# Turning 24 of the 64 output pieces with transposing transfers instead of on TensorE

### What does this kernel compute?

```
xn = layernorm(x)                                # L0_attn_x, [8, 2048, 2048] float32
h  = layernorm(xn) * ln1_w + ln1_b
h  = (h @ in_w + in_b).reshape(B, T, 16, 128)
y  = ssm_heads(h, A, Bm, Cm, Dm)                 # a linear recurrence per head
a  = xn + (y @ out_w + out_b)
m  = layernorm(a) * ln2_w + ln2_b
a  = a + gelu(m @ w1 + b1) @ w2 + b2             # hidden size 8192
r  = sum over the top 2 of 8 experts of combine * (xn @ Wa @ Wb)    # rank 128
out = x + a + r
```

### What was edited?

Pieces 8 to 31 (24 of 64) are no longer turned by TensorE. SyncE issues three groups of four transposing transfers (after pieces 7, 10 and 13 are finished), each 128 partitions by 1024 bf16, from four rows of R into the lower halves of four rows whose pieces are done; each group after the first waits for the one ahead of it. `finish` reads the turned bf16 data from bufA and waits on `tl0`. In units 64 to 71 three pieces are finished per unit instead of two, and units 72 to 75 finish none. The reloads of the parked half of R are issued after pieces 15 (two of the four), 23 and 31 in place of after 7, 15, 23 and 31.

```
--- before.py
+++ after.py
@@ -234,10 +234,14 @@
 
 def pieces_in(u):
 
-    if 58 <= u < 62:
+    if 58 <= u < 60:
         return {4: u - 58}
-    if 62 <= u < 76:
-        return {1: 2 * u - 120, 4: 2 * u - 119}
+    if 60 <= u < 63:
+        return {1: 2 * u - 118, 4: 2 * u - 117}
+    if 64 <= u < 72:
+        return {j: 3 * u - 184 + n for n, j in enumerate((1, 4, 5))}
+    if 72 <= u < 76:
+        return {}
     if 122 <= u < 126:
         return {j: 4 * u - 456 + n for n, j in enumerate((1, 2, 4, 5))}
     if u == 126:
@@ -719,6 +723,18 @@
 
         return ((0, 0), (0, 2), (1, 4), (1, 6), (0, 4), (0, 6), (1, 0), (1, 2))[n - 56]
 
+    def by_dma(n):
+        return 8 <= n < 32
+
+    def quad(q):
+
+        return [2 * q, 2 * q + 1, 2 * q + 8, 2 * q + 9]
+
+    def turned_by_dma(n):
+
+        return bass.AP(bufA, 2 * (n // 8 - 1) * D + n % 8 * 128,
+                       [[NT * D, 128], [8 * D, 2], [D, 2], [1, 128]])
+
     def piece(t, n):
 
         if n >= 56:
@@ -856,13 +872,22 @@
                 e.wait_ge(s[f"qo{(n - 2) % 4}"], 16 * ((n - 2) // 4 + 1))
                 e.dma_start(out=two(xo(n + 2)), in_=piece(d_x_t, n + 2)).then_inc(
                     s[f"gx{(n + 2) % 4}"], 16)
-            if n == 7:
+            if n in (7, 10, 13):
+                q = n // 3 - 1
+                e.wait_ge(s["v_rd"], reads_before(pair_end(8 * q) + 1))
+                if q > 1:
+                    e.wait_ge(s["tl0"], 64 * q - 16)
+                for m, to in zip(quad(q), quad(q - 1)):
+                    e.dma_start_transpose(out=A(to, 0, 1024).rearrange("p (t f) -> p t f", t=8),
+                                          in_=A(m, 0, 1024)).then_inc(s["tl0"], 16)
+            if n == 15:
                 for j in range(4):
                     e.wait_ge(s[f"rp{j}"], 64)
-            if n % 8 == 7:
-                for m in (n // 8 * 2, n // 8 * 2 + 8):
+                e.wait_ge(s["tl0"], 240)
+            for q in {15: (0, 3), 23: (1,), 31: (2,)}.get(n, ()):
+                for m in (2 * q, 2 * q + 8):
                     e.dma_start(out=bass.AP(bufA, m * D, [[NT * D, 128], [D, 2], [1, 1024]]),
-                                in_=d_r1p[:, m:m + 2]).then_inc(s[f"rr{n // 8}"], 16)
+                                in_=d_r1p[:, m:m + 2]).then_inc(s[f"rr{q}"], 16)
         e.wait_ge(s["p_p"], 7 * 120)
         for n in range(16):
             e.dma_start(out=two(xo(32 + n)), in_=piece(d_x_t, 32 + n)).then_inc(s[f"hx{n}"], 16)
@@ -1410,7 +1435,7 @@
                                  start=(k == 0 and j in (0, 1, 3)),
                                  stop=(k == 7), skip_group_check=(j not in (0, 1, 3)))
                 i.then_inc(s["p_p"], 1)
-                if j in turns:
+                if j in turns and not by_dma(turns[j]):
                     turn(turns[j])
         for n in range(61, 64):
             turn(n)
@@ -1824,12 +1849,19 @@
                                        ).then_inc(s["v_e"], 1)
 
         def finish(n):
-            e.wait_ge(s["p_f"], n + 1)
+            if by_dma(n):
+                e.wait_ge(s["tl0"], 48 + 64 * (n // 8))
+            else:
+                e.wait_ge(s["p_f"], n + 1 - 24 * (n >= 32))
             if n < 32:
                 e.wait_ge(s[f"gx{n % 4}"], 16 * (n // 4 + 1))
             else:
                 e.wait_ge(s[f"hx{n % 16}"], 16 * (n // 16 - 1))
-            e.tensor_tensor(xo(n), turned(n), xo(n), ALU.add).then_inc(s["v_f"], 1)
+            out = xo(n)
+            if by_dma(n):
+                out = out.rearrange("p (a b f) -> p a b f", a=2, b=2)
+            e.tensor_tensor(out, turned_by_dma(n) if by_dma(n) else turned(n), out, ALU.add
+                            ).then_inc(s["v_f"], 1)
 
         e.wait_ge(s["v_e"], 32)
         for u in range(NU):
@@ -1874,6 +1906,8 @@
                 out = buf(2)
                 e.wait_ge(s["a_cp"], 3 * n_up + 2)
                 read(5, out, 2, t2f)
+                if 5 in turns:
+                    finish(turns[5])
                 continue
             if 72 <= u < 80 and p % 2 == 0:
                 e.wait_ge(s[f"rr{p // 2}"], 32)
```

### Where does the old version spend its time?

One profiled execution on the slowest core, in us unless ns is written; L12 is line 12 of the kernel. 1 busy time (PEld: TensorE's weight loads), 2 busy tenths in 40 slices (PEclk: granted clock), 3 DMA queues, 4 the chain that ended last, 5 costly groups with the idle time before them and its releaser, 6 DMA issues.

```text
span 2395.7 us, 35711 instructions; the slowest of 8 cores (2386.6 to 2395.7 us)
## 1 busy us (share of the span) xinstructions
PE 2346.1 (98%) x12088; PEld 1098.8 (46%) x12088; DVE 1408.9 (59%) x2356; ACT 558.6 (23%) x806; POOL 207.1 (9%) x360
## 2 busy tenths in 40 slices
PE   5999999999999999999999999999999999999999
PEld 3545545444444444444444444444444444444444
DVE  6512364579889755645555654675665555565566
ACT  4524433211214231032023013003103202301300
POOL 0000001000000001101101101100011011011000
PEclk9999999999999999999999999999999999999999
DMA  9603226575745645545444544788864444444487
GB/s 218 159 11 51 32 36 97 97 142 85 145 99 133 140 88 89 88 89 88 86 87 87 86 87 87 162 165 188 185 131 86 87 87 86 87 88 88 89 186 218
DMA packets 126894, 259.90 MB, mean 108 GB/s; under 512 B 13305, under 2 KB 61945, under 8 KB 124162
## 3 DMA queue, kind: packets, MB, share of 16 engines
q0 software_dynamic: 63776, 170.98, 42.4%
q1 hardware_dynamic: 62946, 86.64, 12.7%
HBM read 395.99 MB, written 32.54 MB: 179 GB/s over the span
## 4 chain that ended last, share of the span: by engine, by line
PE 95%; DMA 3%; DVE 1%; issue 1%; ACT 1%; DVEq 0%; ACTq 0%; POOL 0%; SPq 0%; POOLq 0%
PE pt_a L1408 50%; PE pt_b L1408 14%; PE pt_a L1276 6%; PE pt_a L1054 5%; PE pt_b L1206 5%; PE pt_b L1189 5%; PE pt_a L1305 2%; PE pt_b L1305 2%; PE pt_b L1276 2%; DMA pool<-x 1%; PE pt_a L1175 1%; DMA pool<-wb_p 1%; DMA pool<-w_p 1%; DMA bufB<-t_spill 1%; PE pt_a L1177 1%
## 5 line engine op out<-in xcount | busy, mean ns | idle before, releaser
L1849 DVE TENSOR_TENSOR bufA<-pt_a,bufA 128x512 bf16<-128x512 f32 (+1 forms) x480 | 331.8, 692 | 435.0 <-PE pt_a L1408 431.9
L1408 PE MATMUL pt_a<-bufB,pool 128*128 128x512 bf16 x2248 | 507.2, 379 | 0.9 <-ACT bufA L2054 0.8
L1408 PE MATMUL pt_a<-pool 128*128 128x512 bf16 x1536 | 347.5, 379 | 0.2 <-DVE bufA L1849 0.2
L1408 PEld LDWEIGHTS pt_a<-bufB,pool 128*128 128x128 bf16 x2248 | 219.4, 98 | 263.7 <-issue 1.5
L2054 ACT ACTIVATE bufA<-pt_a 128x512 f32<-128x512 f32 x160 | 95.6, 598 | 817.3 <-PE pt_a L1408 817.2
L1408 PE MATMUL pt_a<-bufB,bufA 128*128 128x512 bf16 x1080 | 245.7, 379 | 0.0
L1408 PEld LDWEIGHTS pt_a<-pool 128*128 128x128 bf16 x1536 | 149.6, 98 | 177.6 <-issue 0.7
L2057 ACT ACTIVATE pool<-bufA,b_c 128x512 bf16<-128x512 f32 x192 | 139.0, 724 | 315.8 <-DVE bufA L1849 315.8
L1849 DVE TENSOR_TENSOR bufA<-pt_b,bufA 128x512 bf16<-128x512 f32 (+1 forms) x160 | 110.6, 691 | 144.9 <-PE pt_b L1408 144.8
L1408 PE MATMUL pt_a<-pool,bufA 128*128 128x512 bf16 x768 | 173.6, 379 | 0.0
L980 POOL DMA_DIRECT2D pool<-w_p x168 | 89.8, 538 | 931.7 <-PE pt_a L1408 926.6
(11 more groups left out here) (210 smaller groups left out, 2524.3 us busy)
## 6 DMA issues: line engine op xcount, KB each, us to landing
pool<-w_p POOLq DMA_DIRECT2D x172, 512.0 KB, 8.2
bufA<-w_p POOLq DMA_DIRECT2D x84, 512.0 KB, 8.2
pool<-x SPq DMA_DIRECT2D x16, 1024.0 KB, 8.5
pool<-out_w_p POOLq DMA_DIRECT2D x32, 512.0 KB, 9.2
pool<-in_w_p POOLq DMA_DIRECT2D x16, 512.0 KB, 7.7
bufA<-x SPq DMA_DIRECT2D x32, 256.0 KB, 5.9
out<-bufA SPq DMA_DIRECT2D x32, 256.0 KB, 5.5
bufB<-x SPq DMA_DIRECT2D x32, 256.0 KB, 11.2
```

What stands on the lines that cost most here:

```text
L1408: i = e.matmul(bank(u, x), wblk(u, b)[:, k * 128:(k + 1) * 128], X_(name, k) if up else H_(name, k), start=(k == 0 and j in (0, 1, 3)), st ...
L1849: e.tensor_tensor(out, bank(u, x), other, ALU.add).then_inc(s["v_rd"], 1)
```

### How fast was the old version?

| what | value |
|---|---|
| time, three runs | 2404.45, 2725.88 and 2563.75 us, median 2563.75 us |
| the profiled execution, its own time | 2397.66 us |
| its span, slowest core (all cores) | 2395.7 us (2386.6 to 2395.7 us) |
| busy share: PE, DVE, ACT, POOL | 98%, 59%, 23%, 9% |
| mean granted TensorE clock of the cores | 0.998 to 0.999 |
| chain that ended last | PE 95%, DMA 3%, DVE 1% |
| pieces 0 to 31, first to last x load used by VectorE | `finish` from 1538.0 to 1751.4 us |
| pieces 32 to 63 | `finish` from 2315.7 to 2392.0 us |

### What happened to the run time?

New time over old: 1.0208, so slower.

The changed kernel is slower: 1.0208 times the kernel before, 95% interval 1.0174 to 1.0243, some 50 us. The interval lies on both sides of 1.02, so whether it is slower by more than 2% is not settled; that it is slower is. Five of its six runs lie between 2444.53 and 2458.18 us.

What follows compares the result with a forecast made beforehand. TensorE, busy throughout the stretches shown at full clock, was taken to bound the kernel. 9.2 us less and 5 us of new waits gave -4 us: 2560 us against 2563.75, range 2385 to 2610 us.

Steps and rivals of the forecast that it cites:

- 9.2 us of TensorE work less: On TensorE: 96 of 256 identity matmuls removed, 96 ns each, 9.2 us, all on the path that sets the end.
- 5 us of new waits: On TensorE: part of VectorE's waits for x, through sums it reads, and weights landing later than 8.3 us; 5 us.
- The step from an engine without gaps to all of it being on the path: On TensorE, busy for all 20 us of either stretch: the 9.2 us leave an engine with no gaps, so all count.
- The order of three per unit: On VectorE: its work stays the same, but three pieces come per unit; no separate size given.
- The transfers' rate: Transposing transfers priced like the parked reload, 512 KB in 6.8 us: 1 MB group about 14 us, 5 to 14 overlapped.
- The forecast's slower case: Transposes at 35 us a group; slacks and queue let some 60 us through, less 9.2: 2615 us; slower by over 2%, 0.10.
- a queue that drains: SyncE's queue holds transfers in order with x loads of 6.1 us; VectorE waits for x once or twice per group.
- The reloads: In SyncE's queue after piece 15: VectorE will wait for x behind 2 MB of reloads; no separate size given.

### Why was the prediction wrong?

The forecast was no change beyond measurement: 9.2 us of TensorE work less, 5 us of new waits, -4 us together. Measured was a loss of some 50 us. Both terms failed, the waits above all. The forecast time of 2560 us says little by itself, since it is the raw median of three widely spread runs less 4 us; the ratio is what counts.

**The main cause.** The changed kernel took 1.0208 times as long because VectorE waited for x loads, 48 to 70.5 us per core against 8.4 us at most before, and TensorE, which needs VectorE's sums, stood still for 30 to 56 us by core. Two parts of the change make those loads late, each for about 0.9%. First the finishing order of three pieces per unit: with it alone, all pieces turned on TensorE, the kernel took 1.0086 times as long. Second the transposing transfers in SyncE's queue: taking only them out of the changed kernel brought it from 1.0208 to 1.0117. The 0.3% between 1.0086 and 1.0117 belongs to the bunched reloads of the parked rows, see below. That the x loads carry most of the loss was shown by keeping every transposing transfer and leaving out the x loads of pieces 8 to 31: 1.0049. That run also took 6 MB off the DMA engines, so the split between waiting in the queue and contention on the DMA engines was not settled.

**What was removed** was forecast as 96 identity matmuls, 9.2 us, all on the path. The work did leave TensorE (24.5 us of identity matmuls became 15.3), but it bought little or nothing. With the reloads where they stood before, cores 0 to 3 ran 20.9 us longer than in the kernel before with these matmuls in place, and 16.2 us longer without them and without any transfer in their place. (These were two chips, and on the second one cores 4 to 7 were granted 0.987 of full clock with the kernel before too, so only cores 0 to 3 are compared.) With the reloads bunched as in the changed kernel the ratio was 1.0083 with them and 1.0117 without. The step from an engine without gaps to all of it being on the path failed, since the same change made gaps in that engine: there the x loads set the pace, and matmuls taken out of a unit that waits mostly lengthen the wait. The clock paid on top: TensorE was granted 0.58 to 0.91 of full clock in the 20 us stretches in which it idled for more than 6 us, a mix of its two levels, 2.4 and 1.2 GHz. By an estimate (9.2 us of matmuls gone, yet TensorE busy for 3.3 us more) that cost the slowest core some 12.5 us. The Trainium skill, page "TensorE: Matmul & The Clock Gate", section "Part 1: The HAM clock gate (the "warmup" mystery)", ties TensorE's clock to how busy the engine is kept; the trace agrees, with 1.00 before the idling and 1.00 again after it.

**The order of three per unit** was said to leave VectorE's work unchanged, and all new waits together were given 5 us. VectorE's work was unchanged (1408.7 us busy against 1408.9); its supply was not. The load of x for a piece is issued only when the piece two before it is finished, after a store in the same queue. Two pieces apart had been 12.5 us; now it was as little as 7.4 us, while a median load, 4.7 to 6.2 us by core before, took 6.2 to 8.4 us in this denser traffic. This part alone was 20 us.

**The transfers' rate** was taken from plain 512 KB reloads: 5 to 14 us for a group of 1 MB. The first group took 34.3 us on the slowest core beside the weight loads. Plain copies of the same bytes in the same place cost 5 us at most by the medians, the transposing ones some 22, so it is not the volume. The forecast's slower case, given one chance in ten, had named 35 us a group and 60 us in all, though its terms (16 and 9 us and as much again) add up to 50, or 41 us after the 9.2 are taken off. The rate was right on the slowest core and the size close, but the second by luck: that case put the whole loss down to slow transfers and the queue behind them, while two fifths of it came with the order alone, and just three of the eight cores waited over 14 us for the first group, while all eight waited for x.

**SyncE as an engine** was missing altogether. The forecast had the transfers standing ahead of the x loads in a queue that drains; the trace shows the issuing engine itself held, 12.1 to 30.1 us for the second group by core, against 0.4 us for an x load. The x load behind them is late because it has not been issued: on the slowest core VectorE had waited 19 us for it when SyncE came to it. What this costs by itself is open. With the second and third group issued one transfer at a time SyncE was held longer still (41 to 65 us by core in all, against 30 to 52 us), and cores 0 to 3 ran 39.1 us longer than in the kernel before, against 39.7 us with the groups left whole and one reload moved.

**The reloads** were rightly named: 2 MB ahead of the x loads made single waits of 15.6 to 21.0 us on seven of the eight cores, and on the slowest core one x load took 21.7 us to land behind them. Their price depends on the kernel. Without transfers and without the 96 matmuls, putting them back where they stood brought some 10 us on cores 0 to 3. Spreading them in the changed kernel (1.0212 against 1.0208), or bunching them in the kernel that turns on TensorE (1.0083 against 1.0086), moved the time by 0.1% or less, as other waits took the place of the long one.

### What carries over to other kernels?

A transfer queue that carries a two-deep chain of load, use and store sets a pace of its own; before work is packed closer or another kind of transfer is put ahead of it, compare the distance between uses with the landing time under the new load, and count the time that the issuing engine is held, which stands in the profile only as the duration of the issue. Time saved on a full engine counts only if the change leaves it full. When one long wait is removed and others of its kind grow in its place, the supply is the limit and not that wait. Where some cores of a chip are granted less clock from the start, compare the cores that keep theirs: here the time of the slowest core showed a gain of 17 us that they did not bear out, and hid one of 10 us that they had.

### What did the runs show of the hardware?

- Transposing transfers between two places in SBUF (128 x 1024 bf16, 256 KB) moved in packets of some 249 bytes on average. On the slowest core four of them took 34.3 us beside weight loads (some 31 GB/s) and under 9 us when no weights were loading (over 117 GB/s); twelve plain copies added 5 us at most to the kernel by the medians.
- The Trainium skill, page "DMA: Bandwidth & Descriptors", section "Latency and other measured facts", gives 261 GB/s as the effective rate of a transposing transfer with a non-contiguous middle dimension, measured in one kernel. No group of the changed kernel came near it: issuing the 1 MB of a group alone took SyncE 5.4 us or more on every core, which keeps the rate under 195 GB/s, so these measurements decide for this case. The same page, section "SDMA does more than copy", calls the transpose one of tiles of 256 bytes; the packets of some 249 bytes agree.
- Issuing one took SyncE 1.2 us at the least and up to 12.5 us in the changed kernel (15.8 us with one per piece), against some 0.4 us for most plain transfers.
